# Routers that keep their weight in TensorE, and attention over edges in three interleaved steps

**Trace summary.** The page is one execution under the profiler, slowest core; times in us unless marked ns, Lnnn a source line. Parts: engine busy times, 40 slices in busy tenths (PEclk is TensorE's granted clock), DMA queues, the critical chain, the costliest instruction groups (busy, mean ns, idle before and its releaser), DMA issues. The chain is left out here.

```text
span 6265.4 us, 75934 instructions
## 1 busy us (share of the span) xinstructions
PE 4689.5 (75%) x19783; PEld 3283.0 (52%) x19783; DVE 3638.1 (58%) x11436; ACT 1709.6 (27%) x5806; POOL 2972.8 (47%) x3099
## 2 busy tenths in 40 slices
PE   1978887886695997776795877579668774878578
PEld 1646555665573443444453555467545553555355
DVE  8877766666344225555344777731367775777732
ACT  1931111111131110001112444313334442444312
POOL 3777756775241007772112766214276643766100
PEclk9989988997697997775797777669867776776669
DMA  1024443443363333332223444136444332444200
GB/s 35 19 74 119 119 101 115 118 119 76 127 196 118 146 147 113 105 106 63 78 80 95 129 115 116 39 104 197 147 125 119 110 79 79 129 113 115 35 10 20
DMA packets 303322, 634.31 MB, mean 101 GB/s; under 512 B 62711, under 2 KB 181006, under 8 KB 299790
## 3 DMA queue, kind: packets, MB, share of 16 engines
q0 software_dynamic: 141536, 372.26, 22.1%
q1 hardware_dynamic: 153582, 250.34, 11.6%
q10 hardware_dynamic: 7872, 7.87, 0.4%
HBM read 512.22 MB, written 118.01 MB: 101 GB/s over the span
## 5 line engine op out<-in xcount | busy, mean ns | idle before, releaser
L2007 POOL DMA_INDIRECT gat_edges_got<-wide_table,gat_edges_index x1248 | 1210.6, 970 | 819.3 <-DVE gat_edges_index L2025 444.3
L2218 PE MATMUL gat_edges_agg<-gat_edges_got,gat_edges_hot 128*128 128x260 f32 x2496 | 1024.2, 557 | 345.4 <-DVE gat_edges_got L2089 252.2
L796 POOL DMA_INDIRECT sage_edges_got<-rows_table,sage_edges_index x832 | 790.5, 950 | 324.0 <-issue 249.8
L2218 PEld LDWEIGHTS gat_edges_agg<-gat_edges_got,gat_edges_hot 128*128 128x128 f32 x2496 | 613.0, 271 | 625.6 <-DVE gat_edges_got L2089 278.0
L2172 ACT ACTIVATE gat_edges_got<-gat_edges_got 128x64 f32<-128x64 f32 x3120 | 753.3, 334 | 0.1
L851 PE MATMUL sage_edges_agg<-sage_edges_got,sage_edges_hot 128*128 128x260 f32 x1664 | 535.6, 433 | 172.0 <-DVE sage_edges_hot L812 101.4
L796 POOL DMA_INDIRECT rel_edges_got<-related_table,rel_edges_index x416 | 394.1, 947 | 551.8 <-SPq L74 425.4
L2099 DVE TENSOR_TENSOR AGG<-AGG,gat_edges_agg 128x260 f32 x1248 | 529.6, 424 | 46.5 <-PE gat_edges_agg L2218 26.4
L851 PE MATMUL rel_edges_agg<-rel_edges_got,rel_edges_hot 128*128 128x256 f32 x832 | 339.4, 521 | 142.2 <-DVE rel_edges_hot L810 65.1
L851 PEld LDWEIGHTS sage_edges_agg<-sage_edges_got,sage_edges_hot 128*128 128x128 f32 x1664 | 289.0, 205 | 298.0 <-DVE sage_edges_hot L812 188.4
L838 DVE TENSOR_TENSOR AGG<-AGG,sage_edges_agg 128x260 f32 x832 | 349.8, 420 | 141.4 <-PE sage_edges_agg L851 137.0
(11 more groups left out here) (485 smaller groups left out, 7688.7 us busy)
## 6 DMA issues: line engine op xcount, KB each, us to landing
related_table<-rel_outs SPq DMA_DIRECT2D x25, 2048.0 KB, 6.3
gat_edges_cold<-cold_hot SPq DMA_DIRECT2D x78, 512.0 KB, 3.7
ffn_experts_w1s<-in_L_ffn_W_dram SPq DMA_DIRECT2D x64, 512.0 KB
ffn_experts_w2s<-in_L_ffn_W_dram SPq DMA_DIRECT2D x64, 512.0 KB
gat_edges_got<-wide_table,gat_edges_index POOLq DMA_INDIRECT x1248
sage_edges_got<-rows_table,sage_edges_index POOLq DMA_INDIRECT x832, 2.8
cold_hot<-sage_edges_sort_flat SPq DMA_DIRECT2D x104, 128.0 KB, 2.1
wide_table<-AGG SPq DMA_DIRECT2D x15, 650.0 KB, 3.4
```

What stands on the lines that cost most here:

```text
L796: gp.indirect_dma_start(out=got[:, r, 0:D], out_offset=None, in_=table, in_offset=bass.IndirectOffsetOnAxis(ap=index[:, r:r + 1], axis=0)) ...
L2007: gp.indirect_dma_start(out=got[:, k, :], out_offset=None, in_=table, in_offset=bass.IndirectOffsetOnAxis(ap=index[:, k:k + 1], axis=0)).t ...
L2218: nc.tensor.matmul(agg[:, c % BANKS, 0:TW], hot[:, c % RING, :], rows_of(b, k), start=True, stop=True).then_inc(summed, 1)
```

**Starting point.**

| | us |
|---|---|
| median of 3 runs (lowest, highest) | 6268.42 (6266.56, 6271.08) |
| the profiled execution | 6267.1 |
| its span | 6265.4 |
| gat0, gat1, gat2 over edges, from the windows of the profile | 644, 647, 639 |
| routers of ffn1, ffn2, ffn3; of ffn0 | 45.5, 46, 46; 53 |

**Task.**

```python
# attention: H heads of 64 features, one row per edge
Wh = x @ W
e = leaky_relu(e_src[src] + e_dst[dst], 0.2)
e_max = segment_max(e, dst)
e_exp = exp(e - e_max[dst])
out = segment_sum(e_exp * Wh[src], dst) / segment_sum(e_exp, dst)
# router: 8 experts, or 4 in the last layer
logits = layernorm(x) @ Wr + br
```

**Patch.** Routers: a class TurnedLogits takes TileProduct's place. The router's weight is now stationary, and the columns of SPAN = 4 tiles (512 rows) move through it. ScalarE adds the bias on the way from PSUM to SBUF, TensorE transposes the four pieces back into one PSUM bank, and VectorE copies all logits in one instruction at the stage's end.

Attention over edges: three steps instead of two. In the slot of batch b, its chunks are scaled, aggregated and added; batch b+1 gets its maxima from the third quarter on, its chain, its find and its exponentials; batch b+2 gets rising, top and the first two quarters of its maxima. VectorE's chains are cut into links, one or two between two chunks. VectorE scales 3 chunks and ScalarE 13; aggregates have 4 PSUM banks instead of 3; the one-hots' ring is 48 instead of 32, and lies in XN. Find becomes three matmuls of 8 columns per chunk that add up in PSUM, and the reduce L2076 goes. Because XN is overwritten, gat2 stores it to DRAM in its terms stage (`also`), and attention_out loads it back in five pieces, issued ahead of the bias.

```diff
+class TurnedLogits:
+    SPAN = 4
...
+    def product(self, pe, g):
+        first, last = self.tiles(g)[0], self.tiles(g)[-1] + 1
...
+        for k in range(KD):
+            ins = self.nc.tensor.matmul(self.wide[:, g % 2, 0:(last - first) * P], self.w[:, k, :], self.cols(g, first, last)[:, k, :],
+                                        start=(k == 0), stop=(k == KD - 1))
+    def turn_back(self, pe, g):
+        pe.wait_ge(self.lines_in, g + 1)
+        for s, t in enumerate(self.tiles(g)):
+            self.nc.tensor.transpose(self.back[:, t * self.width:(t + 1) * self.width], self.lines[:, g % 2, s * P:(s + 1) * P],
+                                     self.m.ident[0:self.width, 0:self.width]).then_inc(self.back_in, 1)
...
+    def line(self, a, g):
...
+        self.nc.scalar.activation(self.lines[:, g % 2, 0:n], self.wide[:, g % 2, 0:n], ACT.Identity, bias=self.b[:, 0:1]).then_inc(self.lines_in, 1)
+    def keep(self, v):
+        v.wait_ge(self.back_in, NT)
+        v.tensor_copy(self.m.LOGIT[:, :, :].rearrange("p t e -> p (t e)"), self.back[:, 0:NT * self.width])
...
             for t in range(NT):
-                if t + 1 < NT:
-                    product.turn(pe, t + 1, normed.ready)
-                product.product(pe, t)
+                g = t // logits.SPAN
+                logits.turn(pe, t, normed.ready)
+                if t % logits.SPAN == 0 and g >= 1:
+                    logits.product(pe, g - 1)
+                if t % logits.SPAN == 2 and g >= 2:
+                    logits.turn_back(pe, g - 2)
...
-    RQ, BANKS = 4, 3
-    RING = 2 * CB
+    RQ, BANKS = 4, 4
+    RING = 3 * CB
-    BY_DVE = (0, 3, 6, 9, 12, 15)
+    BY_DVE = (4, 8, 12)
-        hot = st.sb("hot", [P, RING, P])
+        hot = m.XN[:, :, :].rearrange("p t d -> p (t d)")[:, 0:RING * P].rearrange("p (r n) -> p r n", n=P)
...
+            for b in range(-2, NBT):
+                old, mid, new = b >= 0, 0 <= b + 1 < NBT, b + 2 < NBT
...
+                for k in range(CB):
+                    if old:
+                        if k in (0, 4, 8):
+                            scale(b, k + 4)
+                        add(b, k, windows)
+                    if mid:
+                        if k == 4:
+                            local_largest(b + 1)
+                        if k == 5:
+                            spread_back(b + 1)
...
+                        if k == 12:
+                            weigh(b + 1)
+                        if k == 13:
+                            below(b + 1)
+                    if new and k == 14:
+                        top(b + 2)
+                    if old:
+                        make_hot(b * CB + k + RING)
+                    if mid:
+                        if k == 4:
+                            grow(b + 1)
...
+                        if k == 13:
+                            below_at_most(b + 1)
+                    if new and k == 10:
+                        rising(b + 2)
+                if old and b + RQ < NBT:
+                    indices(b + RQ)
...
                 for k in range(CB):
-                    ins = nc.tensor.matmul(found[:, b % 2, k * wide:(k + 1) * wide], cold[:, b % 2, k, :],
-                                           parts[:, b % 2, k, :, :].rearrange("p s j -> p (s j)"), start=True, stop=True)
+                    for s in range(PARTS):
+                        ins = nc.tensor.matmul(found_of(b)[:, k, :], cold[:, b % 2, k, :], parts[:, b % 2, k, s, :],
+                                               start=(s == 0), stop=(s == PARTS - 1))
...
+            pe.wait_ge(there_in, 4)
+            for b in range(-2, NBT):
+                old, mid, new = b >= 0, 0 <= b + 1 < NBT, b + 2 < NBT
+                for k in range(CB):
+                    if old:
+                        total(b, k)
+                    if mid and k == 0:
+                        local_maxima(b + 1, 2)
+                    if mid and k == 1:
+                        local_maxima(b + 1, 3)
+                    if new and k == 9:
+                        turn_terms(b + 2)
+                    if mid and k == 11:
+                        find(b + 1)
+                    if new and k == 12:
+                        turn_back(b + 2)
+                    if new and k == 15:
+                        local_maxima(b + 2, 0)
+                        local_maxima(b + 2, 1)
...
+            if residual is not None:
+                for g in range(NI):
+                    sp.dma_start(residual[:, g * U:(g + 1) * U, :],
+                                 aside[g * U * P:(g + 1) * U * P, :].rearrange("(t p) d -> p t d", p=P)).then_inc(residual_in[g], 16)
             if spread:
                 spread.load(sp)
...
                 if residual is not None:
+                    v.wait_ge(residual_in[g], 16)
                     me.step(v.tensor_tensor(here, here, residual[:, part, :], ALU.add))
```

More of the change, by code:

```diff
@@ L1135, in _ @@
             normed.load(sp)
-            sp.dma_start(w[:, :, :], weight.rearrange("(k p) n -> p k n", p=P)).then_inc(loaded, 16)
-            sp.dma_start(b[:, :], row(bias)).then_inc(loaded, 16)
+            logits.load(sp)
             if table is not None:
@@ L1147, in _ @@
             normed.start(v, me)
-            for g in range(NI + 2):
+            for g in range(NI + 1):
                 if g < NI:
                     normed.statistics(v, me, g)
-                if 1 <= g <= NI:
+                if g:
                     normed.rows(v, me, g - 1)
[L1153 to L1156, removed]
+            logits.keep(v)
         @block.scalar
         def _(a):
[L1160 to L1165, removed]
+            normed.root(a, 0)
+            for t in range(NT):
+                if t % U == 0 and t // U + 1 < NI:
+                    normed.root(a, t // U + 1)
+                logits.columns(a, t)
+                if t % logits.SPAN == 1 and t > logits.SPAN:
+                    logits.line(a, t // logits.SPAN - 1)
+            for g in range((NT - 2) // logits.SPAN, logits.groups):
+                logits.line(a, g)
         if scale_shift:
@@ L2058, in largest @@
[L2058 to L2061, removed]
-            def fall(b):
[L2065 to L2068, removed]
-                me.step(v.tensor_tensor(drop[:, u, :], drop2[:, u, :], pair[:, u, 0, HEADS:], ALU.subtract))
+                me.count(v.tensor_tensor(pair[:, u, :, HEADS:], by_chunk(most, u), there[:, b * CB:(b + 1) * CB, :], ALU.add))
@@ new lines, in second_part, with third_part, carried @@
+            def second_part(b):
+                me.wait()
+                me.count(v.tensor_copy(parts[:, b % 2, :, 1, :], rest[:, :, :]))
+            def third_part(b):
+                me.wait()
+                v.tensor_tensor(parts[:, b % 2, :, 2, :], rest[:, :, :], parts[:, b % 2, :, 1, :], ALU.subtract).then_inc(parts_in, 1)
+            def carried(b):
+                u, c = b % 2, b * CB
+                me.count(v.scalar_tensor_tensor(out=drop[:, u, :], in0=seen[:, u, :, 0], scalar=m.new[:, c:c + 1], in1=there[:, c, :],
+                                                op0=ALU.add, op1=ALU.add))
@@ L2126, in _ @@
                     first = heads(m.AGG, windows[0])
-                    me.step(v.tensor_tensor(first, first, factor[:, old % 2, :].unsqueeze(2).broadcast_to([P, HEADS, HW]), ALU.mult))
-                scale(old, 0)
-                scale(old, 3)
-                if b < NBT:
-                    rising(b)
-                scale(old, 6)
-                scale(old, 9)
-                for k in range(0, FIRST - 1):
-                    add(old, k, windows)
-                if b < NBT:
-                    top(b)
@@ L2254, in attention_out @@
         own, low_in, exp_in = st.sem("own"), st.sem("low_in"), st.sem("exp_in")
+        residual_in = [st.sem(f"residual_in{g}") for g in range(NI)] if residual is not None else None
         block = st.block()
```

264 lines of the change are left out of this document (161 added, 103 removed).

**Forecast.** No engine filled the old span; VectorE and TensorE waited on each other in attention, and GpSimd was to bind afterwards. Profiled 6267.1 - 200 (attention) - 54 (routers) + 10 (XN) = 6023, as median 6024 us; range 5960 to 6130.

**Outcome.** New time over old: 0.9589, so faster.

The changed kernel took 6011.95 us (median of 4 runs, 6004.41 to 6016.26) against 6267.49 for the kernel before in the same comparison: a ratio of 0.9589, with a 95% interval of 0.9572 to 0.9606. The forecast was 6024. The profiled execution took 6014.7 us with a span of 6012.6, so 252 less than the one that the forecast's sum started from.

A forecast was written before the change was run, and what follows sets the result against it.

The forecast's parts named there:

- GpSimd becomes the bound of the attention stages: Attention slot: 16 gathers on GpSimd take 20.1 to 20.6 us, more than VectorE or TensorE need; chance 0.64.
- The sum of the three stages, -200: Three attention stages: each falls to 577 us from 644, 647 and 639; ends -240 and -80.
- The tail of 40 us: End of each attention stage, after the gathers: 2.5 last rows, 8 seven chunks, 17 next slot, 13 last slot.
- 2.5 for the last rows: Attention tail: the last gathered rows were estimated to take 2.5 us of the 40.
- The 7 us for stray waits: Each attention stage: 7 us added for stray waits, taking the stage from 570 to 577 us.
- VectorE at 18.2 us, about 20 with its waits, and TensorE at 18.0: Attention slot: the other engines' times; as rival bound they give 22.2 us a slot, 6140 us, chance 0.24.
- the 1.8 of the lower end: Attention slot, TensorE: find's 48 passes at 38 ns each, 1.8 us; 5.0 with weight loads, 2 taken.
- -21 for VectorE alone: Routers of ffn1, ffn2 and ffn3: best end of each one's gain, VectorE bounding at 0.78 us a tile with waits.
- 25 x 1.05 + 3 = 29 us, -16: Routers of ffn1, ffn2 and ffn3: forecast time of each, and its gain.
- GpSimd's shift ends at 1574.8: ffn0's router: last copy at 1584.2, the last rows' store needs 3.5 us of the gap, so -6.
- the routers at +18: Routers stay at the lower clock because of the transposes: +18 instead of -54, 6096 us; chance 0.14 with GpSimd bound.
- the slower rival: Attention stages: lower clock takes over, TensorE 25.6 us a slot, stage 698 us, total 6460; chance 0.05.

The follow-up runs named there:

- the rows apart: Changed kernel with the bias loaded ahead of XN's pieces and empty places given different source rows instead of row 0: 5956.9 us, ratio 0.9506.
- the two windows above: gat0 from 3500 to 3850, profiled in the changed kernel (6011.95 us) and in that kernel gathering 12 chunks of 16 from the fifth batch on (5882.6 us).

**Why the prediction was right, step by step.**

**GpSimd becomes the bound of the attention stages**: shown. The gathers follow at 1.267 to 1.271 us, where 1.27 stood in the sum; a slower GpSimd slows the stage by as much, fewer gathers let it go faster, and more work on VectorE is not seen, more on TensorE hardly, in the run that has a profile. That the three-step order is what ended the waits is shown as far as the fourth bank and the split are ruled out; the ring of 48 and the shorter find came with it and were not tested apart. The sum of the three stages, -200, was measured as -199.

**Inside that sum two terms were off and cancelled.** The tail of 40 us was 48 to 51. The term that failed is "2.5 for the last rows": it was 9.3 or 9.4, since the empty places all read row 0. The other terms of the tail, 38 in sum, came to 38 to 42. The late last batch stands in the trace of before, where the forecast didn't look. The window behind gat2's last gather (at 5837.1), columns as in the earlier trace rows:

```profile
5840.00:5846.00 6.00, 3.75 (x20) 2.84 (x20) 4.74 (x16) 5.70 (x24) 0.00 (x0) 1.00 0.98 74
```

DMA is busy for 0.98 at 74 GB/s; in the old order nobody waited for that batch yet. With the rows apart the tail is 40 to 43. The 7 us for stray waits, on the other hand, were not there: 416 gathers went through without one. The tails were forecast 27 us too short in sum and the stray waits 21 too long; that the whole comes within 1 us is luck.

**The slot's other engines.** VectorE at 18.2 us, about 20 with its waits, and TensorE at 18.0 were taken as close seconds. The slot without GpSimd's bound is 18.97, and TensorE's 94% of it are 17.8: that term held. VectorE's did not. Of the 350 us of the two windows above it waits 73.8 and 89.4 for TensorE's aggregates, which leaves 15.0 us a slot in both kernels for everything else, instead of 18.2. So TensorE alone is the second bound, and VectorE has room. Find's 48 passes, at 107.9 us over 78 slots, cost 1.4 us, below the 1.8 of the lower end. The fourth bank, priced at nothing under GpSimd's cover, is worth nothing; what it would be worth without that cover was not tried.

**The routers were mis-sized**: -54 forecast, -67 measured. The clock came as forecast (0.90, where over 0.8 was named). The end of the range, -21 for VectorE alone, doesn't come out of its own terms: 25 x 0.78 + 3 = 22.5 us is -23. For ffn1 to ffn3 the term "25 x 1.05 + 3 = 29 us, -16" was 27.5 us by window, and -19 by the stage. Going back was sized at 1.2 us for four tiles at the lower level and 0.6 at the upper; 2.7 us for 25 tiles are 0.43. In ffn0 the step "GpSimd's shift ends at 1574.8" failed: the shift itself became shorter. Before, GpSimd's 25 tiles took 43.7 us from first to last, after, 37.8, with no idle between. VectorE no longer stops between groups to wait for TensorE's logits, which it did 17 times, mostly for 1.63 us, so GpSimd is fed in time. I had counted only what came behind its end; there 3.4 us were gained (10.7 to 7.4, up to the first use of the logits) and not 6.

**The rule on transposes** (the Trainium skill, TensorE: Matmul & The Clock Gate, "Part 4: PE-mode transpose") says that transposes don't count as work for the clock's upper level, which would have had the routers at +18. The trace doesn't bear that out for transposes among dense passes: ffn1's router runs at a mean of 0.90, and its transposes fell from 447 to 315 ns on average. It starts at 0.50 with ten transposes and the first four passes of 512 columns, the clock rises at 2935.3, while these passes run, and stays up:

```profile
2935.40:2957.40 22.00, 19.29 (x91) 7.72 (x89) 9.40 (x37) 10.58 (x29) 0.00 (x0) 1.00 0.36 120
```

The 40 transposes in that window take 272 to 329 ns, the ten before it 418 to 473. **The rule on short pauses** (the Trainium skill, same page, "A second HAM failure mode: psum-queue depth-cycling") says that such pauses between groups of matmuls swing the clock between its levels. The trace agrees: in the attention stages the mean is 0.70 to 0.72, as before, and windows of 10 us in them have 0.65 and 0.89. It does not sink to the lower level, and the slower rival, which needed less than 0.55, did not come about.

**XN stored and loaded**: +10 forecast, +9.3 measured, at the place and for the reason named; the store is hidden.

**What to carry to other kernels.**

When small dependent links on one engine and their counterparts on another take turns, cut them up and place one link in each gap of a longer, independent work; here that, and not the added PSUM bank, moved the bound to the engine that does nothing but fetch, and the time then followed from the fetch rate. Before pricing a tail, look at the DMA share behind the last issue: here a share near 1 at a low rate marked transfers that were slow in themselves. And where a padded index list is gathered, give the padding different rows, above all where the gathers follow one another as closely as here (1.27 us).

**What the hardware showed that was not expected.**

Gathers whose 128 indices all name one row of DRAM hold the DMA engines longer than gathers of different rows. At 1.27 us apart the engines were busy for 0.99 at 80 GB/s, as against 0.39 at 107 elsewhere in the same stage, and the last rows came 9.3 us after their gather's start instead of 2.8; at 1.90 us apart they were busy for 0.41 at 74, and the last rows came after 3.8. With four instructions that spread the empty places, six gather loops ended 40 us earlier in sum, about the whole of what was measured (39 to 44). Whether one bank of the memory or something ahead of it holds the reads up was not tried.
